# The low-rank stage with its products in three fp32r parts and another order of its blocks

## What was changed

The weights w_r, w_a and w_b are split at the start of the stage into a high part (a copy to fp32r) and a low part (the rest). The turned rows and the turned hidden values are split in the same way, the high part by ScalarE and the low part by VectorE, from the same PSUM bank. Each product becomes three: high by high, high by low, low by high. In the scores, one instruction of 16 columns takes high rows by both parts of w_r, a second one of 8 columns takes low rows by the high part, and VectorE adds the two halves. The product with w_b of tile t comes behind the turn of tile t+1, and the last one of a sequence behind the scores of the next. The rows of the next sequence are turned two by two at the third and the fourth tile. VectorE's work on the next sequence is spread over the tiles, and the choice of experts stands ahead of the last sum of the sequence before. The loads have a semaphore each, w_a comes ahead of the bias, and TensorE turns the first rows without waiting for the weights.

```diff
--- before.py
+++ after.py
@@ -2075,13 +2075,17 @@
 
         w_r = sb("w_r", [P, KD, LE])
         br = sb("br", [P, LE])
-        w_a = sb("w_a", [P, KD, LE * RANK])
-        w_b = sb("w_b", [P, KR, D])
+
+        w_rr = sb("w_rr", [P, KD, 2 * LE], F32R)
+        w_a, w_b = sb("w_a", [P, KD, LE * RANK]), sb("w_b", [P, KR, D])
+        a_hi, a_lo = (sb(n, [P, KD, LE * RANK], F32R) for n in ("a_hi", "a_lo"))
+        b_hi, b_lo = (sb(n, [P, KR, D], F32R) for n in ("b_hi", "b_lo"))
         st6 = sb("st6", [P, TPS, 6])
         mv = sb("mv", [P, TPS, 2])
         sd = sb("sd", [P, 3, TPS])
         xn = sb("xn", [P, TPS, D])
-        xnT = sb("xnT", [P, KD, SEQ])
+        x_hi = sb("x_hi", [P, KD, SEQ], F32R)
+        x_lo = sb("x_lo", [P, KD, SEQ], F32R)
         mx = sb("mx", [P, 4, TPS])
         lg = sb("lg", [P, TPS, LE])
         pr = sb("pr", [P, TPS, LE])
@@ -2090,27 +2094,32 @@
         best = sb("best", [P, TPS])
         sel = sb("sel", [P, TPS, LE])
         hm = sb("hm", [P, 2, LE * RANK])
-        hT = sb("hT", [P, 2, KR, P])
+        hT_hi = sb("hT_hi", [P, 2, KR, P], F32R)
+        hT_lo = sb("hT_lo", [P, 2, KR, P], F32R)
         ps = ctx.enter_context(nc.psum_tensor("f_ps", [P, 8, 512], F32))
 ...
         ident, iota = cst[:, 0, :], tbl[:, 0:LE]
 
         def chunk(c):
             return slice(c * P, (c + 1) * P)
 
-        NORM_AT, TURN_AT = 1, 2
+
+        ROWS = ((), (), (0, 1), (2, 3))
 ...
-            eng.dma_start(w_r[:, :, :], io["w_lr"].rearrange("(k p) n -> p k n", p=P)).then_inc(w_ld, 16)
-            eng.dma_start(br[:, :], io["b_lr"].partition_broadcast(P)).then_inc(w_ld, 16)
-            eng.dma_start(w_a[:, :, :], io["w_a"].rearrange("(k p) n -> p k n", p=P)).then_inc(w_ld, 16)
-            eng.dma_start(w_b[:, :, :], io["w_b"].rearrange("(k p) n -> p k n", p=P)).then_inc(w_ld, 16)
+            eng.dma_start(w_r[:, :, :], io["w_lr"].rearrange("(k p) n -> p k n", p=P)).then_inc(wr_ld, 16)
+            eng.dma_start(w_a[:, :, :], io["w_a"].rearrange("(k p) n -> p k n", p=P)).then_inc(wa_ld, 16)
+            eng.dma_start(br[:, :], io["b_lr"].partition_broadcast(P)).then_inc(br_ld, 16)
+            eng.dma_start(w_b[:, :, :], io["w_b"].rearrange("(k p) n -> p k n", p=P)).then_inc(wb_ld, 16)
             with eng.Fori(0, SEQS) as b:
                 eng.wait_ge(x_upd, b * TPS + TPS)
                 eng.dma_start(io["out"].rearrange("(b t p) d -> b p t d", p=P, t=TPS)[b],
@@ -2118,7 +2127,6 @@
             eng.wait_ge(stored, 16 * SEQS)
 
         def sequences(eng, one):
-
             with eng.Fori(0, SEQS - 1) as b:
                 one(b, False)
             one(SEQS - 1, True)
@@ -2129,32 +2137,45 @@
                 eng.wait_ge(ln_var, b + 1)
                 eng.activation(sd[:, 1, :], sd[:, 0, :], ACT.Sqrt).then_inc(ln_sd, 1)
 
-            def turned_rows(b):
-                for t in range(TPS):
-
-                    eng.wait_ge(xT_ps, b * TPS + t + 1)
-                    eng.activation(xnT[:, :, chunk(t)], ps[:, t % 2, :].rearrange("p (k n) -> p k n", k=KD),
-                                   ACT.Copy).then_inc(xT_ready, 1)
+            def rows_high(b, t):
+                eng.wait_ge(xT_ps, b * TPS + t + 1)
+                eng.activation(x_hi[:, :, chunk(t)], ps[:, t % 2, :].rearrange("p (k n) -> p k n", k=KD),
+                               ACT.Copy).then_inc(x_hi_ready, 1)
+
+            def turned_high(b, t):
+                eng.wait_ge(hT_ps, b * TPS + t + 1)
+
+                eng.wait_ge(o_ps, b * TPS + max(t - 1, 0))
+                eng.activation(hT_hi[:, t % 2, :, :], ps[:, 5 + t % 2, :].rearrange("p (k n) -> p k n", k=KR),
+                               ACT.Copy).then_inc(hT_hi_ready, 1)
 
             def sequence(b, last):
                 eng.wait_ge(lg_ready, b + 1)
                 eng.activation(pr[:, :, :], pr[:, :, :], ACT.Exp).then_inc(pe_ready, 1)
                 for t in range(TPS):
-                    eng.wait_ge(hT_ps, b * TPS + t + 1)
-                    eng.activation(hT[:, t % 2, :, :], ps[:, 5 + t % 2, :].rearrange("p (k n) -> p k n", k=KR),
-                                   ACT.Copy).then_inc(hT_ready, 1)
-                    if t == NORM_AT and not last:
-                        root(b + 1)
-                    if t == TURN_AT and not last:
-                        turned_rows(b + 1)
-
+                    turned_high(b, t)
+                    if not last:
+                        if t == 0:
+                            root(b + 1)
+                        for x in ROWS[t]:
+                            rows_high(b + 1, x)
+
+            eng.wait_ge(wr_ld, 16)
+            eng.activation(w_rr[:, :, 0:LE], w_r[:, :, :], ACT.Copy).then_inc(hi_ready, 1)
             root(0)
-            turned_rows(0)
+            rows_high(0, 0)
+            rows_high(0, 1)
+            eng.wait_ge(wa_ld, 16)
+            eng.activation(a_hi[:, :, :], w_a[:, :, :], ACT.Copy).then_inc(hi_ready, 1)
+            rows_high(0, 2)
+            rows_high(0, 3)
+            eng.wait_ge(wb_ld, 16)
+            eng.activation(b_hi[:, :, :], w_b[:, :, :], ACT.Copy).then_inc(hi_ready, 1)
             sequences(eng, sequence)
 
         @block.vector
         def _(eng):
-            def norm(b, chain):
+            def stats(b, chain):
                 for t in range(TPS):
                     ins = eng.bn_stats(st6[:, t, :], xs[:, b * TPS + t, :])
                 chain.done(ins)
@@ -2162,19 +2183,25 @@
                     ins = eng.bn_aggr(mv[:, t, :], st6[:, t, :])
                 chain.done(ins)
                 eng.tensor_scalar(sd[:, 0, :], mv[:, :, 1], LN_EPS, None, ALU.add).then_inc(ln_var, 1)
+
+            def normal(b, chain):
                 eng.wait_ge(ln_sd, b + 1)
                 chain.done(eng.reciprocal(sd[:, 2, :], sd[:, 1, :]))
                 for t in range(TPS):
                     eng.tensor_scalar(xn[:, t, :], xs[:, b * TPS + t, :], mv[:, t, 0:1], sd[:, 2, t:t + 1],
                                       ALU.subtract, ALU.mult).then_inc(xn_ready, 1)
 
-            def sequence(b, last):
-                chain = Steps(eng, step)
-
+            def rows_low(b, t):
+                eng.wait_ge(x_hi_ready, b * TPS + t + 1)
+                eng.tensor_tensor(x_lo[:, :, chunk(t)], ps[:, t % 2, :].rearrange("p (k n) -> p k n", k=KD),
+                                  x_hi[:, :, chunk(t)].bitcast(F32), ALU.subtract).then_inc(x_lo_ready, 1)
+
+            def choose(b, chain):
                 wide = [P, TPS, LE]
+                parts = ps[:, 2, 0:TPS * 2 * LE].rearrange("p (t j e) -> p t j e", j=2, e=LE)
                 eng.wait_ge(lg_ps, b + 1)
-                chain.done(eng.tensor_tensor(lg[:, :, :], ps[:, 2, 0:TPS * LE].rearrange("p (t e) -> p t e", e=LE),
-                                             spread(br[:, :].unsqueeze(1), wide), ALU.add))
+                chain.done(eng.tensor_tensor(lg[:, :, :], parts[:, :, 0, :], spread(br[:, :].unsqueeze(1), wide), ALU.add))
+                chain.done(eng.tensor_tensor(lg[:, :, :], lg[:, :, :], parts[:, :, 1, :], ALU.add))
                 chain.done(eng.tensor_reduce(mx[:, 0, :], lg[:, :, :], AX_X, ALU.max))
                 eng.tensor_tensor(pr[:, :, :], lg[:, :, :], spread(mx[:, 0, :].unsqueeze(2), wide), ALU.subtract)\
                    .then_inc(lg_ready, 1)
@@ -2194,73 +2221,120 @@
                                              spread(best[:, :].unsqueeze(2), wide), ALU.is_equal))
                 chain.done(eng.tensor_tensor(sel[:, :, :], sel[:, :, :], spread(mx[:, 3, :].unsqueeze(2), wide), ALU.mult))
 
-                def add_out(t):
-                    eng.wait_ge(o_ps, b * TPS + t + 1)
-                    eng.tensor_tensor(xs[:, b * TPS + t, :], xs[:, b * TPS + t, :], ps[:, 7, :], ALU.add)\
-                       .then_inc(x_upd, 1)
-
-
-                for t in range(TPS):
-                    eng.wait_ge(h_ps, b * TPS + t + 1)
-
-                    eng.wait_ge(hT_ps, b * TPS + max(t - 1, 0))
-                    eng.tensor_tensor(hm[:, t % 2, :].rearrange("p (e r) -> p e r", r=RANK),
-                                      ps[:, 3 + t % 2, :].rearrange("p (e r) -> p e r", r=RANK),
-                                      spread(sel[:, t, :].unsqueeze(2), [P, LE, RANK]), ALU.mult).then_inc(h_ready, 1)
-                    if t >= 1:
-                        add_out(t - 1)
-                    if t == NORM_AT and not last:
-                        norm(b + 1, chain)
-                add_out(TPS - 1)
+            def select(b, t):
+                eng.wait_ge(h_ps, b * TPS + t + 1)
+
+                eng.wait_ge(hT_ps, b * TPS + max(t - 1, 0))
+                eng.tensor_tensor(hm[:, t % 2, :].rearrange("p (e r) -> p e r", r=RANK),
+                                  ps[:, 3 + t % 2, :].rearrange("p (e r) -> p e r", r=RANK),
+                                  spread(sel[:, t, :].unsqueeze(2), [P, LE, RANK]), ALU.mult).then_inc(h_ready, 1)
+
+            def turned_low(b, t):
```

(139 more changed lines are left out.)

## The computation

```python
logits = (x_flat @ Wr.T + br) / TEMPERATURE        # x_flat: 2048 x 512, the normed rows; Wr: 8 x 512
probs = jax.nn.softmax(logits, axis=-1)
expert_idx = jnp.argmax(probs, axis=-1)
expert_weight = jnp.max(probs, axis=-1)
h = jnp.einsum('nd,erd->ner', x_flat, A)           # 8 experts x rank 64 = 512 columns
y = jnp.einsum('ner,eor->neo', h, B) * SCALING     # SCALING = 1 / 64
sel = jnp.take_along_axis(y, expert_idx[:, None, None], axis=1)[:, 0, :]
out_flat = sel * expert_weight[:, None]            # x = x + out_flat
```

## The kernel as it stood

| what | value |
|---|---|
| time, median of 3 runs (lowest to highest) | 2917.57 us (2916.97 to 2921.46) |
| the profiled execution | 2922.16 us, span 2920.1 us |
| granted TensorE clock, mean over the span | 0.962 |
| first load of this stage issued | 2740.17 us |
| stretch 2779 to 2828 us: TensorE, VectorE, ScalarE busy | 46.15, 17.11, 11.18 of 49.00 us |
| w_a products (L2246): 128 instructions, sum of busy time | 63.4 us |
| w_b products (L2261): 128 instructions, sum of busy time | 58.9 us |
| ScalarE copy of 128x512 from PSUM as fp32r (L1240, experts) | 597 ns |
| VectorE subtraction of 128x512 into fp32r (L1302, experts) | 691 ns |

### Profiler output for the unedited kernel

How to read it: one execution, slowest core, us unless ns; L and a number is a source line. 1 busy time by engine, 2 the same in 40 slices (tenths; PEclk the granted TensorE clock), 3 DMA queues, 4 the chain that set the end, 5 groups by cost and what they waited for, 6 DMA issues and landing times. The chain is left out here.

```text
span 2920.1 us, 38987 instructions
## 1 busy us (share of the span) xinstructions
PE 2707.2 (93%) x13730; PEld 2093.1 (72%) x13730; DVE 1552.2 (53%) x2878; ACT 1188.1 (41%) x2345; POOL 789.6 (27%) x837
## 2 busy tenths in 40 slices
PE   7899998999699969999999999599999999999798
PEld 4665646656577759999999999477777777777454
DVE  5565656645544434444445554366666566666432
ACT  4333243332222134444445554355555455555211
POOL 0432414234044434444444543111111011110000
PEclk9999999999699989999999999799999999999899
DMA  5000000000200067777778886722322322320000
GB/s 211 1 1 1 1 0 0 0 1 1 75 29 29 30 179 211 197 177 211 196 179 228 243 227 164 240 85 102 116 73 102 107 83 102 116 73 30 30 29 29
DMA packets 139181, 285.11 MB, mean 98 GB/s; under 512 B 29580, under 2 KB 46732, under 8 KB 138988
## 3 DMA queue, kind: packets, MB, share of 16 engines
q1 hardware_dynamic: 108300, 219.17, 22.3%
q0 software_dynamic: 28608, 59.89, 10.4%
q10 hardware_dynamic: 2128, 4.19, 0.4%
HBM read 219.68 MB, written 66.88 MB: 98 GB/s over the span
## 5 line engine op out<-in xcount | busy, mean ns | idle before, releaser
L1361 PE MATMUL e_ps<-e_w_hi,e_x_hi 128*128 128x352 f32 x912 | 314.7, 345 | 0.0
L1362 PE MATMUL e_ps<-e_w_lo,e_x_hi 128*128 128x352 f32 x912 | 297.0, 326 | 0.0
L1363 PE MATMUL e_ps<-e_w_hi,e_x_lo 128*128 128x352 f32 x912 | 295.7, 324 | 0.0
L1668 ACT ACTIVATE t_pr<-t_ps,t_nb,t_rs 128x128 f32<-128x128 f32 (+3 forms) x256 | 156.8, 616 | 261.0 <-DVE t_nb L1785 260.9
L1188 POOL DMA_INDIRECT x_rows<-e_yo,e_idxa x114 | 182.7, 1603 | 32.2 <-POOL e_idxa L1187 32.2
L1919 PE MATMUL t_ps<-t_w_hi,t_x_hi 128*128 128x512 f32 (+1 forms) x512 | 181.9, 355 | 7.0 <-ACT t_qr L1633 5.4
L1979 PE MATMUL t_ps<-t_kT,t_qT 128*128 128x512 f32 (+3 forms) x512 | 177.4, 445 | 2.9 <-issue 2.9
L1240 ACT ACTIVATE e_x_hi<-e_ps 128x512 fp32r<-128x512 f32 x114 | 68.1, 597 | 267.8 <-PE e_ps L1355 267.8
L1361 PEld LDWEIGHTS e_ps<-e_w_hi,e_x_hi 128*128 128x128 f32 x912 | 173.6, 190 | 0.0
L1921 PE MATMUL t_ps<-t_w_hi,t_x_lo 128*128 128x512 f32 (+1 forms) x512 | 173.5, 339 | 0.0
L1920 PE MATMUL t_ps<-t_w_lo,t_x_hi 128*128 128x512 f32 (+1 forms) x512 | 173.4, 339 | 0.0
(11 more groups left out here) (311 smaller groups left out, 6743.8 us busy)
## 6 DMA issues: line engine op xcount, KB each, us to landing
t_w_hi<-att_hi SPq DMA_DIRECT2D x32, 1024.0 KB, 5.2
t_w_lo<-att_lo SPq DMA_DIRECT2D x32, 1024.0 KB, 7.5
e_raw_g<-in_w_gate SPq DMA_DIRECT2D x32, 704.0 KB, 4.1
e_raw_u<-in_w_up SPq DMA_DIRECT2D x32, 704.0 KB, 4.2
e_raw_d<-in_w_down SPq DMA_DIRECT2D x32, 512.0 KB, 4.2
e_a_raw<-in_w_att SPq DMA_DIRECT2D x16, 640.0 KB, 10.8
att_hi<-e_a_hi SPq DMA_DIRECT2D x16, 640.0 KB, 6.5
att_lo<-e_a_lo SPq DMA_DIRECT2D x16, 640.0 KB, 8.7
```

The costliest lines, as they stand in the source:

```text
L1361: eng.matmul(out, hi, w_hi[w][:, q, k, :], start=(k == 0), stop=False)
L1362: eng.matmul(out, hi, w_lo[w][:, q, k, :], start=False, stop=False)
L1363: mm = eng.matmul(out, lo, w_hi[w][:, q, k, :], start=False, stop=(k == ks - 1))
L1668: ins = eng.activation(pr[:, (g * NU + u) % PRS, k * w:(k + 1) * w], ps[:, (g * NU + u) % 2, k * w:(k + 1) * w], ACT.Exp, bias=nb[:, c:c + 1],
```

## On the chip

Faster: a run takes 1.1% less time than it did.

| | before | after |
|---|---|---|
| median of 4 runs | 2917.27 us | 2886.78 us |
| lowest to highest | 2916.61 to 2921.46 us | 2884.76 to 2889.96 us |
| profiled span | 2920.1 us | 2884.5 us |
| low-rank stage: first load issued to the end of the span | 2920.1 - 2740.17 = 179.9 us | 2884.5 - 2737.16 = 147.3 us |

The change made the kernel faster: ratio 0.9892, with a 95% interval from 0.9876 to 0.9907. The stage became 32.6 us shorter. The spans differ by 3.0 us more than the stage, since the profiled run after reached the stage 3.0 us earlier; the code ahead of it is the same, and over the six profiles of this study the first load of the stage is issued between 2737.2 and 2743.6 us.

A forecast was written before the change was run, and what follows sets the result against it. TensorE was taken to set the pace where the change acts. A sequence falls from 38.0 to about 30.1 us, so four save 31.6 us, and the start 1 us: 2917.6 - 31.6 - 1 = 2885.0 us, range 2877 to 2894.

The forecast's parts named there:

- the format: Low-rank products: three fp32r parts at 0.70 us replace two fp32 instructions at 0.86 us, saving 5.1 us per sequence.
- the waits: Before each tile's second product: four 0.69 us waits for ScalarE per sequence vanish behind other products, saving 2.8 us per sequence.
- the start: Start of the low-rank stage: TensorE no longer waits for all weights, scores begin near 2754 instead of 2755.2, 1 us won.
- The rival: Low-rank stage stays at 1.2 GHz: 384 parts cost 0.23 us more each, 2974 us, half gives 2930; little weight, slower 0.03.

## Looking back

### Why the prediction was right, and where its terms were off

**The main cause.** The gain comes from two parts that help each other: products of three fp32r parts in place of two fp32 instructions, and the second product of a tile moved behind the turn of the next tile. With the products alone put back to fp32 the kernel took 2904.4 us, and with the order alone put back 2912.0 us, where the changed kernel takes 2886.8 us; with both put back it took 2919.8 us, ratio 1.0001 to the kernel before (0.9990 to 1.0013). In the low-rank stage the four are 163.7, 170.2, 147.3 and 177.0 us. The low part adds a subtraction of 0.69 us between a turn and its product, so in the old order fp32r saves 6.8 us only, and in the new one 16.4 us.

**Time.** The forecast was 2885.0 us with a range of 2877 to 2894; the measured median is 2886.78 us. The stage became 32.6 us shorter, and the sum had foreseen 31.6 + 1 us. That these two agree is luck in part. The sum had 20.5 us for the format, 11.1 us for the waits and 1 us for the start. Measured one after the other they are 16.4 us for the format (in the new order), 13.3 us for the order (with fp32) and 2.9 us for the rest: one term too large by 4.1 us and two too small by 4.1 us together.

**The format: the largest miss in the sum.** The prediction took every step of the products at full clock, 0.86 us against 0.70 us, which made 5.1 us a sequence and 20.5 us in all. The paces are right: three parts take 0.70 us in the timeline. With fp32 in the new order a sequence from score to score took 34.5 us where the clock stayed up; with fp32r and the scores made 256 columns wide it took 29.4 us, and the difference is the 5.1 us. In the changed kernel itself the format was worth 16.4 us of stage. TensorE ran at its lower level behind each of the three later scores (granted clock 0.50 over the next 2.80 us), so a sequence took 30.9 us and not 30.1. Over the whole stage it was busy at that level for 29.2 us, against 18.5 us with fp32 in the same order. The prediction named this clock as the strongest danger for the whole stage, and gave it no term in the sum. With the scores made wide the clock was 1.00 behind each of the three, and the stage was another 7.1 us shorter.

In the section "Why this matters for your kernels" of the page "TensorE: Matmul & The Clock Gate", the Trainium skill names idle gaps between bursts of matmuls as what lowers the clock. By that rule nothing should fall here, as TensorE is busy for 3.51 of 3.51 us in the second sequence's scores. The trace does not agree: an unbroken stream of narrow products was followed by the lower level, and the same stream of wide ones was not.

**The waits: right in mechanism, with two errors that nearly cancel.** The four waits of 0.69 us a sequence, 11.1 us in all, were to vanish because the copy and the subtraction hide behind other products. They did: the idle time ahead of the second product fell from 8.9 us to 1.3 us, that is by 7.6 us. The kernel before had 13 such waits of 0.69 us and not 16, as in each sequence but the last the turned rows of the next one covered one of them. On the other side a wait costs more than its idle time. In the kernel before a turn and its wait of 0.69 us held TensorE's path for 2808.38 - 2807.09 = 1.29 us, and a turn without a wait for 2786.01 - 2785.57 = 0.44 us, so the wait cost 0.85 us:

```profile
2785.57 0.60 PE L2253 MATMUL f_ps<-cst,f_hm 128*128 128x128 f32 x4
2786.01 1.04 PE L2231 MATMUL f_ps<-cst,f_xn 128*128 128x128 f32 x8
...
2807.09 0.60 PE L2253 MATMUL f_ps<-cst,f_hm 128*128 128x128 f32 x4
```

Thirteen of these make 11.05 us, all but the figure of the sum, out of another count and another price.

The order was worth 13.3 us with fp32. There the idle time made 6.9 - 1.3 = 5.6 us, and TensorE's busy time fell by 7.8 us for the same 512 instructions, from 155.97 to 148.17 us. Of these 7.8 us some 5 us are the clock (an estimate: 29.0 us busy at the lower level in the old order and 18.5 us in the new one, at half the pace), and the rest goes with the overlap that each wait breaks. So the clock took some 5 us from the format's term and gave the order about as much.

**The new waits.** The 1.3 us that are left come at the end of the last sequence, where no rows are turned and the last products follow each other closely: each waits for VectorE's sum to free the only bank of the result (0.43 and 0.87 us in the timeline). The prediction had left no wait in the new order.

**The start.** Forecast: 1 us won. Measured: the scores began 12.5 us after the first load was issued instead of 15.0 us, 2.5 us won. The splitting of w_a took 1.91 us on ScalarE and 2.29 us on VectorE, in one instruction each, where 4 x 0.6 = 2.4 us each had been put down, and ScalarE did not wait for the load of w_a. But 2.0 us of this were lost at once, as the first scores took 6.82 us at the lower level (granted clock 0.50) where they had taken 4.82 us (0.73). The sum had all scores at 3.63 us, as long as later ones of the kernel before.

**The other way.** The rival had the whole stage at the lower level, for 2974 us, or half of it, for 2930 us. It did not happen: the stage was granted 0.88. Of TensorE's 29.2 us at the lower level, 15.5 us lie in the turns, scores and products up to 2761.3 us, and 13.7 us at the end of the three later scores and behind them. The rival's price for a part was also too high: 0.43 us in place of 0.233 us is 0.20 us more, not 0.23 us. The danger was there before the change too, as the kernel before had 20.1 us at that level.

**What stays open.** Why the old order has a lower clock than the new one was not isolated. With the order alone put back the granted clock fell within the scores already (0.78 over those of the second sequence), and TensorE was busy at the lower level for 35.8 us instead of 29.2 us. The waits of up to 1.41 us shortly before the scores are a candidate, but no run took them away alone. The store of the finished sequence, which then runs beside the scores, is not needed for the fall: in the changed kernel the clock falls with no DMA traffic at all in that stretch. Each clock reading rests on one profiled execution of each kernel, with three later scores in it.

### What to carry to other kernels

Three fp32r parts (0.70 us per 128x512 step) show their full advantage over two fp32 instructions (0.86 us) only where the extra subtraction is off the path: change the order of the blocks together with the format, as here one gives 6.8 us without the other and 16.4 us with it. Look at the granted clock behind stretches of narrow matmuls, even where TensorE has no idle time, since the lower level is paid by the wide products that follow; when a scheduling change moves the time by more than its idle time, compare TensorE's busy time for the same instructions, and split it into what ran at the lower clock and what each wait adds beyond its idle time (0.16 to 0.17 us for each here, from start to start). Compare a late stage by its own length, since its start moved by 6.4 us between profiles of kernels with the same code ahead.

### What the runs showed of the hardware

- Narrow products were followed by the lower clock without idle time. Behind 32 products of 16 and 8 columns, 3.51 to 3.86 us long, the granted clock was 0.50, three times out of three; behind 32 products of 256 columns in the same place, 3.64 to 3.78 us long, it was 1.00, three times out of three. An instruction of 256 columns cost hardly more than one of 16 (3.64 / 32 = 0.114 us, and 3.78 / 32 = 0.118 us later, against 0.110 us).
- With fp32 products around narrow scores the clock did not fall each time. In the new order it was 1.00 behind the first two of three scores and 0.64 behind the third; in the kernel before it was 1.00 behind the first and fell behind the second (0.67) and within the third (0.78). So the format by itself does not keep it up.
- At 1.2 GHz 32 narrow products take 6.82 us, and at 2.4 GHz 3.49 us.
- A wait on TensorE costs more than its idle time: with 0.69 us idle a turn took 0.85 us more from its start to the start of the next block, and with 1.41 us idle 1.58 us more.
- A fp32r part of 512 columns takes 0.233 us at 2.4 GHz and 0.43 us at 1.2 GHz, less than twice as long. For back-to-back matmuls of 512 columns the Trainium skill gives 426.7 ns at the lower level and 215.7 ns at the upper one ("TensorE: Matmul & The Clock Gate", section "Wait — 56ns, not 53.3ns?"). The trace agrees at the lower level (0.43 us); at the upper one this stream of weight loads and matmuls is slower than that, 0.233 us.
